# Edge indices turned during the weight loads, slice weights built in layer 2, layer 2's features among layer 1's last tiles

**Profile.** One profiled execution on the slowest core, in us unless ns is written; L12 is line 12 of the kernel. 1 busy time (PEld: TensorE's weight loads), 2 busy tenths in 40 slices (PEclk: granted clock), 3 DMA queues, 4 the chain that ended last, 5 costly groups with the idle time before them and its releaser, 6 DMA issues. The chain is left out here.

```text
span 3158.6 us, 59317 instructions
## 1 busy us (share of the span) xinstructions
PE 2204.3 (70%) x10982; PEld 1797.8 (57%) x10982; DVE 2176.8 (69%) x8199; ACT 1034.9 (33%) x2718; POOL 1869.0 (59%) x1979
## 2 busy tenths in 40 slices
PE   2899996166666666666774366666666666679999
PEld 2566664155655555566662255555655565556668
DVE  2677774477777777777772477777777777787742
ACT  0355553033333333333340133333333333344420
POOL 0122222777777777777727777777777777704433
PEclk7899998577787777777787577777777777789989
DMA  6111111444444444444414444444444444311204
GB/s 128 32 44 47 45 44 58 131 113 112 112 112 112 112 112 112 113 112 112 110 41 133 112 112 112 112 113 112 113 112 112 113 112 112 104 47 59 70 26 142
DMA packets 178799, 303.40 MB, mean 96 GB/s; under 512 B 55647, under 2 KB 121441, under 8 KB 178066
## 3 DMA queue, kind: packets, MB, share of 16 engines
q0 software_dynamic: 84864, 228.80, 26.6%
q1 hardware_dynamic: 92434, 72.56, 7.9%
q10 hardware_dynamic: 1280, 0.01, 0.0%
HBM read 268.12 MB, written 33.08 MB: 95 GB/s over the span
## 5 line engine op out<-in xcount | busy, mean ns | idle before, releaser
L811 POOL DMA_INDIRECT rows<-table,idx_now x1664 | 1579.2, 949 | 506.9 <-issue 474.0
L1144 PE MATMUL p_part<-window,scaled 128*128 128x128 f32 x6656 | 1243.4, 352 | 228.0 <-DVE scaled L953 165.7
L1144 PEld LDWEIGHTS p_part<-window,scaled 128*128 128x128 f32 x6656 | 1108.4, 255 | 322.9 <-ACT acc L1071 175.3
L1071 ACT ACTIVATE acc<-p_part 128x254 f32 x1664 | 638.6, 384 | 1204.5 <-PE p_part L1144 1109.6
L953 DVE TENSOR_TENSOR scaled<-rows,p_w 128x512 f32<-128x512 f32 x832 | 565.1, 679 | 57.7 <-ACT fades L1057 55.8
L963 DVE SCALAR_TENSOR_TENSOR acc<-acc,fades,p_part 128x1 f32 x3328 | 554.4, 207 | 16.4 <-ACT acc L1071 8.1
L949 DVE TENSOR_TENSOR window<-p_w,rel 128x256 f32<-128x256 f32 x832 | 348.6, 419 | 122.5 <-PE p_part L1144 84.1
L1095 PE MATMUL p_e<-ident,el 128*128 128x128 f32 x52 | 20.5, 395 | 343.1 <-ACT el L1047 343.1
L474 POOL DMA_INDIRECT er_start<-fe,start_i x49 | 49.3, 1006 | 308.0 <-DVE fe L559 308.0
L1095 PEld LDWEIGHTS p_e<-ident,el 128*128 128x128 f32 x52 | 8.7, 167 | 351.9 <-issue 351.9
L840 DVE TENSOR_TENSOR e<-p_e,er_now 128x128 f32<-128x128 f32 x52 | 15.2, 292 | 264.5 <-PE p_e L1095 264.5
(11 more groups left out here) (276 smaller groups left out, 2473.8 us busy)
## 6 DMA issues: line engine op xcount, KB each, us to landing
rows<-table,idx_now POOLq DMA_INDIRECT x1664
table<-fe SPq DMA_DIRECT2D x98, 132.0 KB, 1.8
x_rows<-xm SPq DMA_DIRECT2D x49, 128.0 KB, 1.7
x<-x_rows SPq DMA_DIRECT2D x49, 128.0 KB, 2.2
x<-in_x SPq DMA_DIRECT2D x48, 128.0 KB, 2.1
jx<-in_x SPq DMA_DIRECT2D x48, 128.0 KB, 2.2
out<-y SPq DMA_DIRECT2D x48, 128.0 KB, 1.7
dst_i<-in_dst_seq SPq DMA_DIRECT2D x52, 65.0 KB
```

Source lines behind the costliest of these rows:

```text
L811: nc.gpsimd.indirect_dma_start(out=rows[q][:, s, :], out_offset=None, in_=d[f"table{layer}"], in_offset=bass.IndirectOffsetOnAxis(ap=idx_n ...
L1071: A(c.acc[:, :, bass.ds(at[s % 8] + 1, P - 1)], p_part[s % RING][:, 0:2 * P].rearrange("p (a n) -> p a n", a=2)[:, :, 1:P], ACT.Copy).then ...
L1144: m = M(p_part[s % RING][:, a * P:(a + 1) * P], scaled[:, at, s % 2, a * P:(a + 1) * P], window[:, at, s % 2, :], start=True, stop=True)
```

**Timings so far.**

| | before |
|---|---|
| median of 3 runs | 3159.76 us (3158.71 to 3160.09) |
| the profiled execution, its own time | 3160.35 us |
| span of its trace | 3158.6 us |
| granted TensorE clock, mean | 0.799 |
| busy PE / DVE / ACT / POOL | 70% / 69% / 33% / 59% |

**Task.**

```python
x = x + _L0_gnn_ref(_layernorm(x, axis=-1), ..., node_type_24, src, dst)
# _L0_gnn_ref: encoder (256+256 -> 1024, norm, relu, -> 256), then twice:
def _gat_layer(h, W, attn_l, attn_r, bias, src, dst):
    feat = (h @ W.T).reshape(-1, H, HID)               # H = 4, HID = 64
    el = jnp.einsum('nhd,hd->nh', feat, attn_l)
    er = jnp.einsum('nhd,hd->nh', feat, attn_r)
    e = jax.nn.leaky_relu(el[src] + er[dst], NEG_SLOPE)
    a = ...                                            # softmax of e over each destination's edges
    out = jax.ops.segment_sum(a[:, :, None] * feat[src], dst, num_segments=N)
    return jax.nn.relu(out + bias.reshape(1, H, HID)).reshape(-1, H * HID)
x = x + _L0_ffn_ref(_layernorm(x, axis=-1)[None], ...)[0]
# _L0_ffn_ref: slice_weights = softmax((x_mid @ W_slice + b_slice) / temp), ...
```

**Modification.** In the weights block the edge indices and two rows (each tile's first and last destination) are issued on ScalarE's queue, waited for by semaphores of their own, and cast and transposed ahead of the work on the weights. The starts and ends of tiles come from these two rows, broadcast by TensorE, instead of three strided loads onto four partitions; `first_id` is copied from `seq`. The zeros of `er_start2` are written during the encoder, and the loads of `gat_b` go to layer 1. The slice block's weights are loaded and built at the start of layer 2's edges. `second_features` is dissolved: in the last batch of layer 1, ScalarE rectifies pieces of `acc` whose nodes are surely complete, and TensorE, VectorE, SyncE and GpSimd make layer 2's features after given tiles, through six buffers and three PSUM banks.

```diff
-                    for i in range(2):
-                        load(c.gat_b[:, i, :], d[f"b{i + 1}"].rearrange("(k p) -> p k", p=P))
-                    load(wxT[:], d["W_xT"].rearrange("(h c) n -> c h n", c=SD))
-                    load(wsl[:], d["W_slice"])
-                    load(bx[:], d["b_x"].rearrange("(h c) -> c h", c=SD))
-                    load(bsl[:], bcast_rows(d["b_slice"], P, SG))
-                    load(temp[:], bcast_rows(d["temperature"], P, SH))
-                    load(c.b_out[:], bcast_rows(d["b_out"], P, D))
-                    for g in range(7):
-                        rows = min(P, ET - g * P)
-                        load(src_i[0:rows, g, :], d["src"][g * P:g * P + rows, :])
...
-                    dst_at = d["dst_seq"]
-                    load(c.base[:], bass.AP(dst_at.tensor, dst_at.offset + 1, [[0, 1], [P, ET]]))
-                    for i, at in enumerate((1, 0, P)):
-                        load(ends[:, i, :], bass.AP(dst_at.tensor, dst_at.offset + at, [[0, HEADS], [P, ET]]))
-                    load(c.first_id[:], bass.AP(dst_at.tensor, dst_at.offset + 1, [[EPP, P], [1, 1]]))
...
                 sp.wait_ge(v_step, 1)
                 flat = EP * HEADS // P
-                for e in (d["er_start1"], d["er_start2"]):
-                    v = e.rearrange("(p a) h -> p (a h)", p=P)
-                    for o in range(0, flat, 2048):
-                        w = min(2048, flat - o)
-                        sp.dma_start(v[:, o:o + w], zeros[:, 0:w]).then_inc(zeroed, 16)
-                sp.wait_ge(zeroed, 16 * 2 * -(-flat // 2048))
+                v = d["er_start1"].rearrange("(p a) h -> p (a h)", p=P)
+                for o in range(0, flat, 2048):
+                    w = min(2048, flat - o)
+                    sp.dma_start(v[:, o:o + w], zeros[:, 0:w]).then_inc(zeroed, 16)
+                sp.wait_ge(late_in, 16 * 4)
+                sp.wait_ge(zeroed, 16 * -(-flat // 2048))
...
+                rest_of = ET - WHOLE * P
+                for t, n in ((src_i, "src"), (dst_i, "dst")):
+                    act.dma_start(t[:, 0:WHOLE, :],
+                                  d[n][0:WHOLE * P, :].rearrange("(g p) e -> p g e", p=P)).then_inc(edges_in, 16)
+                    act.dma_start(t[0:rest_of, WHOLE, :], d[n][WHOLE * P:ET, :]).then_inc(edges_in, 16)
+                dst_at = d["dst_seq"]
                 with nc.allow_non_contiguous_dma(reason="short vectors"):
+                    for t, at in ((c.base, 1), (lasts, P)):
+                        act.dma_start(t[:], bass.AP(dst_at.tensor, dst_at.offset + at, [[0, 1], [P, ET]])).then_inc(rows_in, 16)
+                    act.dma_start(seq[:], bass.AP(dst_at.tensor, dst_at.offset, [[EPP, P], [1, EPP + 1]])).then_inc(seq_in, 16)
                     act.wait_ge(pool_done, 2)
...
+                dve.wait_ge(edges_in, 16 * 4)
+                for rows, gs in ((P, slice(0, WHOLE)), (ET - WHOLE * P, slice(WHOLE, WHOLE + 1))):
+                    link(V.tensor_copy(src_f[0:rows, gs, :], src_i[0:rows, gs, :]))
+                    link(V.tensor_copy(dst_f[0:rows, gs, :], dst_i[0:rows, gs, :]))
+                    link(V.tensor_tensor(rel_f[0:rows, gs, :], dst_f[0:rows, gs, :],
+                                         dst_f[0:rows, gs, 0:1].broadcast_to([rows, gs.stop - gs.start, P]), ALU.subtract))
+                    v_at[f"rel{gs.start}"] = n[0]
+                dve.wait_ge(rows_in, 16 * 2)
+                link(V.tensor_copy(base_f[:], c.base[:]))
+                link(V.tensor_copy(lasts_f[:], lasts[:]))
+                v_at["rows"] = n[0]
+                for g in range(7):
+                    rows = min(P, ET - g * P)
+                    dve.wait_ge(p_step, pe_at[f"turn{g}"])
+                    q = pm[6 + g % 2]
+                    link(V.tensor_copy(c.idx[:, g * P:g * P + rows], q[:, 0:rows]))
+                    link(V.tensor_copy(c.rel[:, g * P:g * P + rows], q[:, 256:256 + rows]))
+                    v_at[f"turn{g}"] = n[0]
+                dve.wait_ge(fold_in, 16 * 11)
...
+                dve.wait_ge(a_step, 2)
+                first, last, before = c.base_bc[0:HEADS, :], ends[:, 1:ET + 1], ends[:, 0:ET]
+                link(V.tensor_tensor(same[:, 0, :], first, before, ALU.is_equal))
+                link(V.tensor_tensor(c.single[:], first, last, ALU.is_equal))
...
+                v = d["er_start2"].rearrange("(p a) h -> p (a h)", p=P)
+                for o in range(0, flat, 2048):
+                    w = min(2048, flat - o)
+                    sp.dma_start(v[:, o:o + w], c.acc[:, 0, 0:w]).then_inc(zeroed, 16)
...
+def complete_after(j):
...
+    return -(-(E - N + P * (j + 1)) // P)
+RECTIFIED_AT = {}
+for _m in range(len(NODE_CHUNKS)):
+    _s = max(0, complete_after(4 * _m + 3) + 3 - (ET - TPB))
+    RECTIFIED_AT.setdefault(min(_s, TPB), []).append(_m)
+FEATURES_AT = {t: [] for t in range(TPB + 1)}
+for _j in range(NT):
+    _s = max(max(0, complete_after(4 * (_j // 4) + 3) + 4 - (ET - TPB)), 1 + 5 * _j // 7)
+    FEATURES_AT[min(_s, TPB)].append(_j)
...
+                if layer == 1:
+                    for j in range(NT):
+                        sp.wait_ge(fe_ready, j + 1)
+                        sp.dma_start(d["table2"][j * P:(j + 1) * P, :], fe[j % HELD_FE][:]).then_inc(stored[j % HELD_FE], 16)
+                    for r in range(HELD_FE):
+                        sp.wait_ge(stored[r], 16 * len(range(r, NT, HELD_FE)))
...
+                def features(j):
+                    if j >= HELD_FE:
+                        dve.wait_ge(stored[j % HELD_FE], 16 * (j // HELD_FE))
+                        dve.wait_ge(scattered[j % HELD_FE], 16 * (j // HELD_FE))
+                    dve.wait_ge(fe_done, j + 1)
+                    V.tensor_copy(fe[j % HELD_FE][:], p_fe[j % 3][:, 0:ROW]).then_inc(fe_ready, 1)
...
+                def slice_weights():
+                    def step(ins):
+                        ins.then_inc(slice_v, 1)
+                    def after(name):
+                        dve.wait_ge(slice_v, SLICE_V.index(name) + 1)
+                    def turned(name):
+                        dve.wait_ge(slice_p, SLICE_P.index(name) + 1)
+                    dve.wait_ge(slices_in, 16 * 6)
+                    step(V.tensor_copy(bx_w, bx[:].unsqueeze(2).broadcast_to([SD, SH, P])))
+                    step(V.tensor_scalar(temp[:], temp[:], 0.1, 5.0, ALU.max, ALU.min))
+                    step(V.memset(ones[:], 1.0))
+                    after("temp")
+                    step(V.reciprocal(c.inv_temp[:], temp[:]))
+                    after("inv_temp")
+                    by = c.inv_temp[:].unsqueeze(2).broadcast_to([P, SH, SG])
+                    for k in range(2):
+                        turned(f"wc{k}")
+                        step(V.tensor_tensor(c.wc[:, k, :].rearrange("p (h g) -> p h g", h=SH),
+                                             p_part[k][:].rearrange("p (h g) -> p h g", h=SH), by, ALU.mult))
+                    cb = c.wc_bias[:].rearrange("p (h g) -> p h g", h=SH)
+                    turned("bias")
+                    step(V.tensor_tensor(cb, p_part[2][:].rearrange("p (h g) -> p h g", h=SH),
+                                         bsl[:].unsqueeze(1).broadcast_to([P, SH, SG]), ALU.add))
+                    after("bias")
+                    step(V.tensor_tensor(cb, cb, by, ALU.mult))
+                    turned("centre")
+                    for k in range(2):
+                        i = V.scalar_tensor_tensor(out=c.wc[:, k, :], in0=p_part[3][:], scalar=-1.0 / D, in1=c.wc[:, k, :],
+                                                   op0=ALU.mult, op1=ALU.add)
+                    step(i)
+                    after("centred")
...
+                        if layer == 1 and not ahead:
+                            for j in FEATURES_AT.get(2 * p - 2, []) + FEATURES_AT.get(2 * p - 1, []):
+                                features(j)
...
+                def rectify(m):
+                    act.wait_ge(bias_in, 16 * 2)
+                    act.wait_ge(fixed, min(ET, complete_after(4 * m + 3)) + RING)
+                    o, w = NODE_CHUNKS[m]
+                    for a in range(2):
+                        i = A(c.acc[:, a, o:o + w], c.acc[:, a, o:o + w], ACT.Relu, bias=c.gat_b[:, 0, a:a + 1])
+                    i.then_inc(h_ready, 1)
...
+                def slice_weights():
+                    pe.wait_ge(slices_in, 16 * 6)
+                    for k in range(2):
+                        for h in range(SH):
+                            m = M(p_part[k][:, h * SG:(h + 1) * SG], wxT[:, h, k * P:(k + 1) * P], wsl, start=True, stop=True)
...
+                def features(j):
+                    pe.wait_ge(h_ready, j // 4 + 1)
+                    if j < 3:
+                        pe.wait_ge(prep_by_act, by_act(NB - 1, "fades"))
+                    else:
+                        pe.wait_ge(fe_ready, j - 2)
+                    for k in range(2):
```

(160 more changed lines are left out.)

132 lines of the change are left out of this document (13 added, 119 removed).

**Outcome.** New time over old: 0.9827, so faster.

| | before | after |
|---|---|---|
| median | 3159.93 us (3158.71 to 3160.24, 4 runs) | 3105.11 us (3101.99 to 3107.54, 4 runs) |
| ratio, 95% interval | | 0.9827 (0.981 to 0.9844) |
| the profiled execution, its own time | 3160.35 us | 3106.86 us |
| span of its trace | 3158.6 us | 3105.1 us |

The kernel is 54.8 us faster. The forecast was 3085 us (3066 to 3106): right in direction, and the median lies 0.9 us inside the upper end; two of the four runs (3106.86 and 3107.54) lie above it.

The account below looks back on a forecast made before the run. Small loads were taken to bound the weights block, and GpSimd's scatters the stretch between the layers, with TensorE a second limit. Gains of 55 and 20 us gave 3160 - 55 - 20 = 3085 us, range 3066 to 3106.

Parts of the forecast that it names:

- GpSimd's pace sets this stretch: Between the layers, GpSimd sets the pace: 49 scatters from 1644.81 to 1706.25, one each 1.28 us.
- the first scatter could come 25 us earlier: Last batch of layer 1: first tile copied at 1615.15, so scatters may start near 1620 and end near 1681.
- TensorE becomes a second limit: Between the layers: matmuls for 32 tiles and 49 feature tiles take 19 + 47 = 66 us from 1615, again 1681.
- 20 us remain: Between the layers: gain left after the earlier scatters, TensorE's limit and waiting between engines; 20 us.
- The 5 us that the forecast took off for waiting between engines: Between the layers: waiting between the four engines in their fixed orders adds about 5 us.
- the encoder's first load come at 42 us: Weights block: strided loads removed, slice weights moved, indices turned early; first load at 42 instead of 96.95, gaining 55 us.
- what stays behind the weights: Weights block: only the fold, label table and comparisons of tile ends stay; encoder's first load estimated at 42 us.
- in layer 2 they hide: Start of layer 2: the slice weights should hide in the wait for its first gathers.
- a weights block that ends between 35 and 55 us: Weights block: the span of end times that the forecast's range covers, 35 to 55 us.
- 5 us between the layers: Between the layers: low end of the gain the range covers, 5 to 30 us.
- The way to the slower side: Both stretches: chained feature tiles stretch 62 us of scatters towards 130, small loads hold the encoder until about 95; 3175 us.

**Why the prediction was right, and where it was off.**

**Main cause.** The kernel is 54.8 us faster for two reasons that add up. The encoder starts earlier because the weights block no longer does its work on edges and slices behind one wait for all loads: with the new weights block alone the kernel took 3124.02 us, 36.3 us less than before. And GpSimd's 49 scatters between the layers start while layer 1's last batch still runs: with that part alone it took 3140.57 us, 19.7 us less.

**Between the layers: right in mechanism and size.** The forecast said that GpSimd's pace sets this stretch, that the first scatter could come 25 us earlier, that TensorE becomes a second limit, and that 20 us remain. In the kernel with this part alone the first scatter came 23.9 us earlier and the gain was 19.7 us; with the whole change TensorE was busy for 56.4 of 60 us in the last batch. The 5 us that the forecast took off for waiting between engines were lost, but in part elsewhere: the 48 intervals between scatters took 62.7 us in place of 61.4, and the handover from the last scatter to layer 2's first row grew by 2.6 to 2.8 us (11.2 to 11.3 us in the kernels with the move, 8.5 to 8.6 in those without). No term named the handover, so the agreement to 0.3 us is in part luck. Why the handover grew stays open.

**The weights block: mechanism right, term too large.** The forecast let the encoder's first load come at 42 us, for a gain of 55 us; it came at 58.31, for 38.6 us. The step that failed is the estimate of what stays behind the weights. It counted the fold (weights multiplied into weights), the label table and the comparisons of tile ends, and took all work on edges as done before the weights arrive. That amounts to leaving the label part nearly where it was: on VectorE it ended at 31.02 us before, and a load at 42 lets it end near 36. It ended at 52.11. The change had put the edge work ahead of the label table in the fixed orders of VectorE and TensorE, and that edge work itself waits for a late load. VectorE stood still from 17.05 to 25.53 us for a row of 832 numbers that took 21.2 us to land; the copies of the turned indices stood behind that row, TensorE's broadcast of the rows behind the copies, and the label table's matmuls, which began at 15.81 before and could begin at 10.95, began at 36.88.

What the order costs was shown with all loads untouched: with the table moved ahead of the turning, and the casts of the rows behind it, the encoder started at 50.33 us and the kernel took 3094.85 us, 10.3 us less (8.6 us when each is taken against its own run of before). Loading the rows ahead of the indices instead left the time at 3104.79 us, because the indices then landed 9.5 us later; so exchanging the two loads is no cure, but no run had the row early and the indices unchanged. Of the 16.3 us that the term was too large, 8.0 are thus found. The other 8 were not tried. In that run the chain still began with the late row, at 25.59 us, and went through the broadcasts of the rows (26.84 to about 32.8 us), which were in no term of the forecast. Without them the chain would next have met the attention vectors, whose last load landed near 29.7 us (an estimate: issued at 23.07, 6.6 us to landing), so they explain about 3 us at most.

A third piece of order shows in the trace of the changed kernel and was not tried either. VectorE stood still for 11.62 us until 43.56, waiting for TensorE's small products, while the 5.6 us of comparisons stood behind the label rows in its order; their last input was ready at 37.9. Ahead of the label rows they would fit into that gap, and the label rows would then be VectorE's last work, ending at 52.11. As an estimate from these rows that is worth at most 5 us, since ScalarE's last copy in the block ends at 52.89. In the kernel with the table moved ahead the gap closes 1 us after these inputs are ready, so the two would not add.

**What the block's gain is made of.** On VectorE, a wait of 40.05 us is gone, the work behind it fell from 25.3 to 5.6 us, and the label rows end 21.1 us later: 38.6 us. Putting the three strided loads back delayed the encoder by 13.3 us (3117.60 us). Putting the slice weights back delayed it by 9.4 us (3111.15 us); in layer 2 they hide, as the forecast said. The remaining 16 us were not isolated by a run. Where the strided loads stood before they may well have cost more than these 13.3 us: the load that VectorE waited for was issued behind them, at 66.31, and behind the load of `first_id`, which the forecast did not name:
```profile
54.61 11.66 SPq L149 DMA_DIRECT2D first_id<-in_dst_seq  x1
```

**The range held in part by luck.** It was built on a weights block that ends between 35 and 55 us, and the block ended at 58.31, outside. With the worse of its own ends, a block ending at 55 and 5 us between the layers, the sum would be 3113 us and not the 3106 at which the range stops. The total fell inside because the other part gave nearly what was forecast.

**The way to the slower side** had each feature tile run as a chain, and the small loads still holding the encoder until about 95 us. Neither happened: the scatters kept 1.31 us each, and the encoder started at 58.31.

**What to carry to other kernels.**

Moving work ahead of a wait pays only as far as the fixed order of each engine lets the rest pass: list, for each engine, what stands ahead of the long chain and which load that waits for, and put work whose data is there into those gaps. Here putting one load first made another 9.5 us late; changing the order of the consumers was worth 8.6 to 10.3 us where changing the order of the loads was worth nothing. Moving work forward also has a price: what it overtakes comes later (here the label rows, by 21.1 us). Work that only waits for a serial engine (here GpSimd's scatters) can start under the last batch of the stage before; how far is bounded by the other engines there (here TensorE, then busy for 56.4 of 60 us).

**What the runs showed of the hardware that was not expected.**

Three loads of 3328 separate 4-byte numbers each held SyncE's queue for 25.26 us before and for 33.83 us where they were put back beside other loads; there 48 us passed from the first issue to the landing (16.99 to 65.43). But how long a load holds its queue is not set by its own size. Right behind the strided loads, the 128 numbers of `first_id` held it for 11.66 us, and in after the two rows of 832 numbers each, one behind the other, took 0.65 and 4.29 us to issue. Both stood behind other loads on their queue; no run separates what held them.

TensorE's clock moved with its work. In the kernel with the label table moved ahead of the turning of the indices, the granted clock fell at the end of the turning, in which TensorE was busy for about half the time, and before the pause from 21.2 to 26.8 us in which it did nothing. It stayed at the lower of its two levels (1.2 GHz, 0.50) while the rows were broadcast and for the first 5 us of the fold, and rose after TensorE had worked without a pause from 26.84:
```profile
16.00:21.00 5.00, 2.62 (x15) 1.44 (x14) 4.49 (x15) 0.00 (x0) 0.00 (x0) 0.99 1.07 261
21.00:26.00 5.00, 0.17 (x2) 0.00 (x0) 1.15 (x4) 1.28 (x1) 0.00 (x0) 0.50 1.47 123
26.00:36.00 10.00, 9.15 (x24) 4.73 (x24) 1.23 (x4) 1.83 (x4) 0.00 (x0) 0.50 0.47 159
36.00:42.00 6.00, 6.00 (x17) 4.77 (x18) 5.33 (x7) 1.08 (x3) 0.00 (x0) 0.55 0.01 1
42.00:48.00 6.00, 5.01 (x23) 3.94 (x21) 5.69 (x10) 2.44 (x7) 0.00 (x0) 1.00 0.00 0
```
The fold's 32 matmuls took 9.91 us there and 7.37 us in after at 1.00 (2.4 GHz). The encoder did not wait for them, since VectorE ended last; on the chain lay the 16 small products ahead of the fold, 3.58 us in place of 1.85. "TensorE: Matmul & The Clock Gate" of the Trainium skill, Part 1, says that an idle array falls back to 1.2 GHz. The trace of after agrees: TensorE's last work of the block ends at 52.46 us, and the granted clock reads 0.70 from 54 to 56 us and 0.50 from 56 to 58. In the kernel of the windows above it fell while TensorE still worked.

At the start of a trace the reading needs care. In after the windows read 1.00 from 16 to 41 us, but the first broadcast of the rows took 2.07 us there as it did at 0.50 in the kernel of the windows above, and a 128x128 turning took 0.45 us where it took 0.30 us in that kernel at 0.99.
